# Part of the first four output tiles' product made inside the last head pair, and the MLP weights' split and gate moved to GpSimd

## The diff under test

The output projection's tiles 0 to 3 are begun in double steps 3 to 6 of the last pair: one tile in each, after the scores and ahead of the product with the values, for head pairs 0 to 4 (15 of a tile's 24 matmuls). These four tiles now lie two to a bank in PSUM banks 6 and 7, which the ring of score maxima has left by then; one start flag serves both tiles of a bank. After the last pair they need only head pairs 5 to 7 (9 matmuls), and tiles 4 to 7 are made as before. VectorE's additions to the residual wait for both tiles of a bank. The remaining part of W1 and the gating of W2 go from VectorE, where they lay between residual tiles 1, 2 and 3, to GpSimd. The transposes of the next sample's first half follow tile 3 and no longer tile 2. The sums and products are the same.

```diff
--- before.py
+++ after.py
@@ -57,6 +57,7 @@
 SPLIT_STEP = 13
 LN3_BEFORE = 3
 LN1_AFTER = 3
+LN0_AFTER = 3
 
 
 
@@ -111,6 +112,9 @@
         return p, 0
     return None
 
+
+EARLY_HEADS = 5
+EARLY_TILES = {3: 0, 4: 1, 5: 2, 6: 3}
 
 POOL_PAIR = 2 * (TT - 1)
 POOL_ADDS = PAIRS * POOL_PAIR - len(VECTOR_ADDS)
@@ -319,6 +323,7 @@
         ring = [ps[:, n, :] for n in (6, 7, 5, 0, 1)]
 
         y_ps = [ps[:, n, 0:D] for n in range(4)]
+        early_ps = [ps[:, 6 + n // 2, n % 2 * D:(n % 2 + 1) * D] for n in range(TPC)]
 
         def lnT_ps(b, k, h, j):
 
@@ -639,7 +644,13 @@
                 for_pairs(pair)
                 another = b < B - 1
 
-                layer_norm(b, 1)
+                pool.wait_ge(w1h_done, b + 1)
+                g_.tensor_tensor(W1l[:, :, :], W1s[:, :, :], W1h[:, :, :].bitcast(F32), ALU.subtract).then_inc(w1l_done, 1)
+                layer_norm(b, 1, [0])
+                pool.wait_ge(w2_ld, 16 * (b + 1))
+                g_.tensor_tensor(W2s[:, :, :], W2s[:, :, :], gates[:, b, 1:2, :].to_broadcast([P, MB, D]),
+                                 ALU.mult).then_inc(w2f_done, 1)
+                layer_norm(b, 1, [1])
 
                 for k in (1, 2):
                     pool.wait_ge(bias_done, 3 * b + k)
@@ -723,8 +734,10 @@
 
 
                 j = b * 24 + j0 + t
-                dve.wait_ge(y_full, j + 1)
-                v.tensor_tensor(xs[:, t, :], xs[:, t, :], y_ps[t % 4], ALU.add).then_inc(resid_done, 1)
+                shared = j0 == 0 and t < TPC
+                dve.wait_ge(y_full, j + 2 if shared and t % 2 == 0 else j + 1)
+                src = early_ps[t] if shared else y_ps[t % 4]
+                v.tensor_tensor(xs[:, t, :], xs[:, t, :], src, ALU.add).then_inc(resid_done, 1)
 
             def over_sums(b, p, c, part=None):
 
@@ -820,17 +833,6 @@
                 i = v.tensor_tensor(xs[:, hs, :], xs[:, hs, :], gbias[:, :, :].to_broadcast([P, hs.stop - hs.start, D]), ALU.add)
                 if hs.stop == TT:
                     i.then_inc(bias_done, 1)
-
-            def split_w1(b):
-
-                dve.wait_ge(w1h_done, b + 1)
-                v.tensor_tensor(W1l[:, :, :], W1s[:, :, :], W1h[:, :, :].bitcast(F32), ALU.subtract).then_inc(w1l_done, 1)
-
-            def gate_w2(b):
-
-                dve.wait_ge(w2_ld, 16 * (b + 1))
-                v.tensor_tensor(W2s[:, :, :], W2s[:, :, :], gates[:, b, 1:2, :].to_broadcast([P, MB, D]),
-                                ALU.mult).then_inc(w2f_done, 1)
 
             def split_w2(b):
 
@@ -967,10 +969,6 @@
                         residual(b, 0, t)
                         dve.wait_ge(resid_done, b * 24 + t + 1 + Y_CREDIT)
                         tile_statistics(xs, t)
-                        if t == 1:
-                            split_w1(b)
-                        if t == 2:
-                            gate_w2(b)
                     statistics(b, 1, h)
                     scale_rows(b, 1, h, xs)
                 for n in range(NC * MB):
@@ -1418,19 +1416,23 @@
                            pb[:, s % 4, h, :], start=(t == 0), stop=(t == TT - 1))
                 i.then_inc(pv_done, 1)
 
-            def product(b, j0, t, terms, n, ready=None):
+            def product(b, j0, t, terms, n, ready=None, first=0, early=False):
 
 
                 j = b * 24 + j0 + t
-                pe.wait_ge(resid_done, j + 1)
-                for k in range(n):
+                to = early_ps[t] if j0 == 0 and t < TPC else y_ps[t % 4]
+                shared = j0 == 0 and t < TPC
+                if j0 > 0:
+                    pe.wait_ge(resid_done, j + 1)
+                for k in range(first, n):
                     if k == n - 1 and ready is not None:
                         pe.wait_ge(ol_last, ready)
                     for lhs, rhs in terms:
-                        i = mm(y_ps[t % 4], lhs[:, k, t * P:(t + 1) * P], rhs[:, k, :],
-                               start=(k == 0 and lhs is terms[0][0] and rhs is terms[0][1]),
-                               stop=(k == n - 1 and lhs is terms[-1][0]))
-                i.then_inc(y_full, 1)
+                        i = mm(to, lhs[:, k, t * P:(t + 1) * P], rhs[:, k, :],
+                               start=(k == 0 and lhs is terms[0][0] and rhs is terms[0][1] and not (early and t % 2)),
+                               stop=(not early and k == n - 1 and lhs is terms[-1][0]), skip_group_check=shared)
+                if not early:
+                    i.then_inc(y_full, 1)
 
             def of_parts(xh_, xl_, wh_, wl_):
 
@@ -1509,6 +1511,14 @@
                         wanted = product_beside(p, d)
                         if wanted:
                             projection(b, wanted[0], wanted[1], RING[b, p, wanted[1]][0])
+                        if last and d in EARLY_TILES:
+                            t = EARLY_TILES[d]
+                            if t % 2 == 0:
+                                pe.wait_ge(ring_free[t // 2], RING[b, "end"][t // 2] + 1)
+                            if t == 0:
+                                pe.wait_ge(wol_done, 2 * b + 2)
+                                pe.wait_ge(ol_done, b * (PAIRS - 1) + EARLY_HEADS)
+                            product(b, 0, t, of_parts(OTh, OTl, Woh, Wol), EARLY_HEADS, early=True)
                         if d > 0:
                             pv(b, p, 2 * d - 2)
                             pv(b, p, 2 * d - 1)
@@ -1522,7 +1532,6 @@
                 for_pairs(pair)
                 pv(b, PAIRS - 1, STEPS - 2)
                 pv(b, PAIRS - 1, STEPS - 1)
-                pe.wait_ge(wol_done, 2 * b + 2)
                 pe.wait_ge(ol_done, (b + 1) * (PAIRS - 1))
                 for t in range(TT):
                     if t == 0:
@@ -1530,14 +1539,14 @@
                         pe.wait_ge(ol_last, 2 * b + 1)
 
                     product(b, 0, t, of_parts(OTh, OTl, Woh, Wol), PAIRS,
-                            2 * b + 2 if t == TPC else None)
+                            2 * b + 2 if t == TPC else None, first=EARLY_HEADS if t < TPC else 0)
                     if t == 0:
                         row_sums(b, PAIRS - 1, 1)
                     if t == 2:
 
                         pe.wait_ge(o_free, (b + 1) * PAIRS * 2 + 1)
                         pe.wait_ge(ring_free[2], RING[b, "end"][2] + 1)
-                    if b < B - 1 and t in (2, 5):
+                    if b < B - 1 and t in (LN0_AFTER, 5):
                         layer_norm(b + 1, 0, t // 4)
                     if t == 6:
                         layer_norm(b, 1, 0)
```

## The computation

```python
def _attention(x, W_qkv, W_out, b_out):          # HEADS, DH = 16, 64
    q, k, v = jnp.split(x @ W_qkv, 3, axis=-1)
    attn = jnp.einsum('bqhd,bkhd->bhqk', q, k) * DH ** -0.5
    attn = jax.nn.softmax(attn, axis=-1)
    out = jnp.einsum('bhqk,bkhd->bqhd', attn, v).reshape(Bq, Tq, INNER)
    return out @ W_out + b_out                     # INNER = 1024, output 256 wide
...
x = x + g_msa * _attention(_modulate(_layernorm(x), sh_msa, sc_msa), W_qkv, W_out, b_out)
x = x + g_mlp * _ff(_modulate(_layernorm(x), sh_mlp, sc_mlp), W1, b1, W2, b2)   # MLP = 1024
...                                                # then the linear-attention block
```

## Baseline

| what | us |
|---|---|
| median of three runs (lowest to highest) | 1122.8 (1117.0 to 1122.97) |
| the profiled execution's own time | 1122.88 |
| its span in the trace | 1121.2 |
| TensorE busy | 1081.1 (96%) |
| ScalarE busy | 732.3 (65%) |
| VectorE busy | 728.1 (65%) |
| GpSimd busy | 679.3 (61%) |

### Profiler output for the unedited kernel

One profiled execution on the slowest core, in us unless ns is written; L12 is line 12 of the kernel. 1 busy time (PEld: TensorE's weight loads), 2 busy tenths in 40 slices (PEclk: granted clock), 3 DMA queues, 4 the chain that ended last, 5 costly groups with the idle time before them and its releaser, 6 DMA issues. The chain is left out here.

```text
span 1121.2 us, 17684 instructions
## 1 busy us (share of the span) xinstructions
PE 1081.1 (96%) x6816; PEld 710.3 (63%) x6816; DVE 728.1 (65%) x1106; ACT 732.3 (65%) x864; POOL 679.3 (61%) x379
## 2 busy tenths in 40 slices
PE   4999999999999998999999999999999999999996
PEld 4656555656556654788786566565556565458985
DVE  4656566556656668876884556565666666777675
ACT  2266777777777778484255777777777777856343
POOL 2069787979787979000113977977979797801001
PEclk9999999999999999999999999999999999999998
DMA  6000100000000010201002010000000000020100
GB/s 164 20 1 10 39 20 1 11 10 11 10 1 10 11 48 1 86 1 48 1 1 85 10 38 11 11 10 1 20 9 3 11 1 1 1 85 1 39 1 38
DMA packets 27364, 24.63 MB, mean 22 GB/s; under 512 B 6416, under 2 KB 24720, under 8 KB 27280
## 3 DMA queue, kind: packets, MB, share of 16 engines
q1 hardware_dynamic: 24928, 22.95, 6.7%
q10 hardware_dynamic: 2352, 0.53, 0.2%
HBM read 21.38 MB, written 2.10 MB: 21 GB/s over the span
## 5 line engine op out<-in xcount | busy, mean ns | idle before, releaser
L778 DVE TENSOR_REDUCE mpart<-ps 128x1 f32<-128x512 f32 x512 | 329.2, 685 | 206.2 <-PE ps L1366 205.5
L636 POOL TENSOR_TENSOR acc<-acc,pb 128x1024 f32<-128x1024 f32 x176 | 431.2, 2450 | 42.0 <-ACT pb L1186 22.9
L1186 ACT ACTIVATE pb<-ps 128x1024 f32<-128x1024 f32 x256 | 258.5, 1022 | 143.8 <-PE ps L1396 143.0
L1417 PE MATMUL ps<-pb,vn 128*64 128x512 f32 x1024 | 247.5, 605 | 0.9 <-ACT o_raw L1160 0.9
L1146 ACT COPY ps<-mb 128x1024 f32<-128x1024 f32 x222 | 225.8, 1017 | 18.1 <-ACT pb L1186 0.7
L1366 PE MATMUL ps<-pt 64*128 64x512 f32 x1536 | 233.1, 408 | 4.4 <-DVE mpart L778 3.8
L1366 PEld LDWEIGHTS ps<-pt 64*128 64x128 f32 x1536 | 133.6, 184 | 124.0 <-issue 86.6
L1396 PE MATMUL ps<-pt 64*128 64x512 f32 x1536 | 200.1, 391 | 3.8 <-ACT ps L1146 3.3
L1396 PEld LDWEIGHTS ps<-pt 64*128 64x128 f32 x1536 | 142.8, 184 | 46.6 <-ACT ps L1146 11.2
L503 POOL TENSOR_SCALAR veps<-mv 128x4 f32<-128x4 f32 x16 | 8.8, 549 | 210.8 <-DVE mv L708 210.7
L1417 PEld LDWEIGHTS ps<-pb,vn 128*64 128x64 f32 x1024 | 62.4, 136 | 114.2 <-issue 83.0
(11 more groups left out here) (161 smaller groups left out, 1641.0 us busy)
## 6 DMA issues: line engine op xcount, KB each, us to landing
wraw<-in_L_cond_W_qkv_dram SPq DMA_DIRECT2D x32, 128.0 KB, 2.3
xs<-in_x_dram SPq DMA_DIRECT2D x4, 512.0 KB, 4.6
wvraw<-in_L_cond_W_qkv_dram SPq DMA_DIRECT2D x16, 128.0 KB, 2.2
Wof<-in_L_cond_W_out_dram SPq DMA_DIRECT2D x2, 1024.0 KB, 5.4
W1s<-in_L_cond_W_dram SPq DMA_DIRECT2D x2, 1024.0 KB, 4.8
W2s<-in_L_cond_W_dram SPq DMA_DIRECT2D x2, 1024.0 KB, 7.1
out_dram<-xs SPq DMA_DIRECT2D x4, 512.0 KB, 2.7
x_next<-in_x_dram SPq DMA_DIRECT2D x2, 512.0 KB, 4.9
```

Of the source, the lines that this page charges most:

```text
L636: g_.tensor_tensor(acc[:, c, :, :], other, pb[:, s % 4, :, :], ALU.add).then_inc(presum_done, 1)
L778: v.tensor_reduce(mpart[:, h * TPC + t, kc:kc + 1], ring[bank], AX.X, ALU.max).then_inc(ring_free[bank], 1)
L1186: a.activation(pb[:, s % 4, :, :], st[s % 2], ACT.Exp, scale=DH ** -0.5).then_inc(exp_done, 1)
L1417: i = mm(o_ps[h * DH:(h + 1) * DH, :], vn[p // 2 % 2][:, t, p % 2 * P + h * DH:p % 2 * P + (h + 1) * DH], pb[:, s % 4, h, :], start=(t == ...
```

## Expected

TensorE was taken to bound the kernel around the change, ScalarE and VectorE to pace the last pair; 2 x (2.2 - 0.9), about 2.7 us off 1122.8, gave 1120.0 us, between 1112 and 1125.

## Timing with the edit

Change in run time: +0.85%.

The changed kernel takes 1130.04 us (median of 11 runs, 1125.15 to 1130.87) against 1117.43 us (median of 11 runs, 1116.45 to 1123.22) of the kernel before: ratio 1.0085, 95% interval 1.0064 to 1.0107, slower by somewhat under one per cent. The times of one kernel fall into groups a few us apart (before: 1116.45 to 1117.43 and 1122.47 to 1123.22 us; changed: 1125.15 and 1126.27, and 1129.75 to 1130.87 us), so a quotient of two medians can mix groups; the ratios are taken over all times, and every profiled execution, like the 1122.8 us known at the prediction, lies in the upper group of its kernel. The profiled execution took 1130.11 us, its span is 1128.4 us, 7.2 us longer than the span before.

What follows compares the result with a forecast made beforehand.

Steps and rivals of the forecast that it cites:

- 7.0 us of matmuls per sample go into the last head pair: Product stage to last pair: 60 matmuls per sample at 0.117 us each move, 7.0 us; nothing is saved by itself.
- 2.2 us of it vanish in TensorE's gaps: Inside the last pair: TensorE's idle gaps absorb at most 2.2 us per sample of the moved matmuls.
- the pair ends some 4.8 us later: Last pair: TensorE, not ScalarE, paces double steps 4 to 6, and the pair ends some 4.8 us later.
- The rival that it feared most: Eight insertions: each also costs a refill such as 0.81 us, 6.5 us in all, giving about 1126.5 us; no separate chance.
- a gain of about 2.7 us: Whole kernel: 2 x (2.2 - 0.9), about 2.7 us off 1122.8.
- 0.9 us that TensorE waits for the layer norm: Behind the last pair: loss subtracted per sample in the sum; the wait ahead of the MLP was estimated at about 1 us.
- the work moved to GpSimd leaves VectorE's chain: Behind the last pair: the moved work leaves VectorE's chain, only keeping TensorE's layer norm wait small; no size of its own.
- TensorE's wait for the rows: Ahead of the MLP: TensorE waits about 1 us per sample for the layer norm, as the shorter product stage covers less.

## Review

### Why the prediction was wrong

**Main cause.** The kernel became 0.85% slower (medians 1130.04 us against 1117.43; ratio 1.0085, interval 1.0064 to 1.0107) because the W1 split and the W2 gate, once on GpSimd, hold VectorE's operations between SBUF tiles until GpSimd is done, just where the shortened product stage has no more cover for that. With the early tiles kept, but with the W1 split left out and the gate cut to 16 of 256 columns, so that hardly any of this work is done on any engine, the kernel took 1118.93 us, 0.9986 of before (0.9964 to 1.0008), and its span was 1118.3 us instead of 1128.4. With one operation of the gate's size put back on GpSimd, on data that nothing uses, it took 1123.76 us, 1.0046 of before (1.0023 to 1.0069).

**What was right: the pair.** The prediction said that 7.0 us of matmuls per sample go into the last head pair, that 2.2 us of it vanish in TensorE's gaps, and that the pair ends some 4.8 us later. Up to the first product matmul behind the pair it was 4.87 us in the first sample; from the MLP of the first sample to that point in the second it was 3.15 us, so there the gaps took up more than forecast. The rival that it feared most, a refill of TensorE's weights of 0.81 us at each of eight insertions, did not show as an extra cost.

**What agreed in part by luck: the gain without the hold.** The prediction gave a gain of about 2.7 us, 2.2 us per sample in the gaps less 0.9 us that TensorE waits for the layer norm. With GpSimd free of the two operations, which that kernel leaves out, the span is 2.9 us shorter than before. But the terms differ: of 14.0 us moved in both samples, 8.4 came back as later pairs, so the gaps took up 5.6 us and not 4.4. And the stretches behind the pair became 11.0 us shorter (21.58 and 19.88 us, against 27.10 and 25.41), so 3.0 us were lost there and not 1.8; of these, 2.6 are TensorE's waits for the last pair's reciprocals (1.31 and 1.30 us), and none is a wait for the layer norm's rows. The two misses nearly cancel, and in the times even the 2.9 us are no difference that can be told.

**What was wrong: the move to GpSimd.** The step that failed is "the work moved to GpSimd leaves VectorE's chain, but TensorE was not waiting for it; it only keeps that wait small". It counted the move as a relief for VectorE and gave it no price. The move did not free VectorE's chain. Per sample the two operations took 4.5 us of VectorE before (twice 2.27 us). On GpSimd each takes about 4.57 us, and in that time VectorE's normalise took 2.46 and 2.48 us instead of 0.69, and the first of the four operations that make the layer norm's rows 4.57 and 4.54 us instead of 0.4. TensorE's wait for the rows, put at about 1 us per sample, was 3.02 and 4.28 us.

**What was left out: the clock.** At those waits the granted clock fell to 0.50, the 1.2 GHz level, for about 3 us: from 484.5 to 487.5 us, after the first sample's wait had ended at 482.89, and from 1023.7 to 1027.0 us in the second, whose wait ended at 1023.75. From the transposes of the rows to the MLP's first matmul it took 5.31 and 5.28 us, against 4.26 and 4.31 us with GpSimd free: 1.0 us per sample. The prediction had no term for it.

**The sum.** In the changed kernel the two stretches from the last pair to the MLP take 51.58 us together (25.81 + 25.77); with GpSimd free they take 41.46. Of the 10.1 us between them, 7.3 are the waits for the rows (3.02 + 4.28), 2.0 are the clock, and 0.8 lie ahead of the waits. With one GpSimd operation on unused data alone, in the gate's place, they take 46.45 us: about 5.0 us belong to the gate's place. The other 5.1 come only with the W1 split on top; they hold the 2.0 us of the clock, and the split was not run by itself.

**Why the move had a purpose and failed at it.** With the early tiles but split and gate back on VectorE the kernel took 1124.76 us, 1.0042 of before (1.0018 to 1.0066): the 4.5 us then lie in VectorE's chain, and TensorE waits 1.49 and 3.25 us for the rows. With the move but without the early tiles it took 1120.85 us, 1.0018 (0.9994 to 1.0042): the row operations took 5.59 us, and TensorE, still busy with full tiles, did not wait for them.

**What the page before could have shown.** VectorE's operations that read PSUM did not slow: in the changed kernel the reciprocal took 3.36 us, most of it beside the W1 split, as it did before without it. Those between SBUF tiles did, in the kernel before already. This is one group of 32 equal VectorE operations there, with its minimum, median and maximum in ns:

```profile
L788 DVE TENSOR_SCALAR mlb<-mx x32: 693/695/2880, 51.7 to 969.7; 128x1024 f32<-128x1024 f32 x32
```

Twelve of the 32 took over 1 us, and each of them began while GpSimd was running. And this is the timeline of the last pair before the change, first sample: two additions, the first of them begun beside GpSimd's subtraction, and, later, two more with GpSimd idle.

```profile
437.34 2.83 POOL L570 TENSOR_TENSOR OTl<-OT,OTh 128x1024 fp32r<-128x1024 f32 x1
...
437.85 4.74 DVE L908 TENSOR_TENSOR acc<-acc,pb 128x1024 f32<-128x1024 f32 x2
...
451.98 2.55 DVE L908 TENSOR_TENSOR acc<-acc,pb 128x1024 f32<-128x1024 f32 x2
```

Taken singly, the first two additions took 3.40 and 1.23 us, the later two 1.22 and 1.23. An operation of one shape that takes 693 ns here and 2880 ns there is a sign of a hold, and the lane beside it says by whom. The Trainium skill says it too (GPSIMD Engine Reference, Specifications): GpSimd shares its SBUF interfaces with VectorE, and contends with VectorE instructions that have two SBUF inputs or run in a two-port mode. The trace agrees: the held operations are a tensor_tensor with both inputs in SBUF (0.69 to 2.46 us) and a tensor_scalar between SBUF tiles (0.40 to 4.57 us). That the tensor_scalar is one that uses both read ports rests on the Trainium skill (VectorE: DVE Perf Modes, Mode 2×_2P); no run here shows the mode itself.

**What stays open.** It was not shown why the granted clock fell at waits of 3.02, 4.28 and 3.25 us but not at one of 3.13.

### What to carry to other kernels

Work that is moved from VectorE to GpSimd does not run beside VectorE for free: before the move, look in the trace for VectorE operations of one shape with a wide spread of durations, and count the whole GpSimd operation as time in which VectorE's SBUF-to-SBUF work can stand still. When matmuls are taken out of a stage, ask which chain on another engine they covered; here some 5.5 us less cover per sample turned a harmless hold into TensorE's wait, and the wait into a lower clock on top.

### What was not expected of the hardware

- A VectorE operation between SBUF tiles that begins beside a GpSimd operation can be held until about that operation's end: the first row operation took 4.57 us instead of 0.4 beside a gate of 4.57 us, and in the run with GpSimd's operation on unused data one row operation took 4.69 us beside one of 4.65 us. (Times on GpSimd are rough.)
- The hold goes the other way too: in the kernel before, a GpSimd addition that began 0.20 us behind a VectorE tensor_scalar of 0.69 us took 2.73 us (at 126.34 us), and one of the same shape with no such neighbour 2.38 us (at 122.46 us).
- TensorE's granted clock fell to 0.50 for about 3 us at waits of 3 to 4 us, 1.0 us lost per sample, in a kernel whose mean granted clock still reads 0.994.
